# Gathering P V in two blocks of four key chunks a half, and a one-operand join of the partial maxima

## What was changed

P V is gathered in two blocks of four key chunks (32 matmuls each, after units 20 and 4) and no longer in four of two. The sums of P stay behind the gather after unit 20. The counts of the semaphore `gathered` follow. The partial maxima are stored unnegated, the two parts of a row side by side, and a reduction over one operand joins and negates them.

```diff
-        PER = U // 4
+        BLOCKS = 2
+        PER = U // BLOCKS
+        CHUNKS = KC // BLOCKS
         GATHER_AT = 5
-        SUM_STEP = 2
+        SUM_STEP = 1
         BEFORE_SUMS = SUM_STEP * PER + GATHER_AT
...
-        neg_part = [sb(f"neg_part{p}", [P, NB, COLS]) for p in range(2)]
+        part_max = [sb(f"part_max{p}", [P, COLS, NB]) for p in range(2)]
...
-                for kc in range(2 * step, 2 * step + 2):
+                for kc in range(CHUNKS * step, CHUNKS * (step + 1)):
...
-                            gather(i - 1 if r == 0 else i, (r + 3) % 4, 3)
+                            gather(i - 1 if r == 0 else i, (r + 3) % 4, BLOCKS - 1)
...
-                        act.wait_ge(gathered, n * 4 + (kc // 2 - 3))
+                        act.wait_ge(gathered, n * BLOCKS + (kc // CHUNKS - (BLOCKS - 1)))
...
-                    nc.vector.tensor_reduce(neg_part[odd][:, j, col:col + 1], bank[:], mybir.AxisListType.X, ALU.max,
-                                            negate=True).then_inc(m_free, 1)
+                    nc.vector.tensor_reduce(part_max[odd][:, col, j:j + 1], bank[:], mybir.AxisListType.X, ALU.max
+                                            ).then_inc(m_free, 1)
...
-                nc.vector.tensor_tensor(neg_max[:], neg_part[odd][:, 0, :], neg_part[odd][:, 1, :], ALU.min
+                nc.vector.tensor_reduce(neg_max[:], part_max[odd][:], mybir.AxisListType.X, ALU.max, negate=True
                                         ).then_inc(neg_made, 1)
```

More of the change, by code:

```diff
@@ L530, in half @@
                         load_head(g, p, h)
-                    sp.wait_ge(gathered, n * 4)
+                    sp.wait_ge(gathered, n * BLOCKS)
                     load_v(g, p)
@@ L636, in _ @@
             halves(pe, half)
-            gather(NH // 4 - 1, 3, 3)
+            gather(NH // 4 - 1, 3, BLOCKS - 1)
             make_sums(NH - 1, 1)
@@ L672, in take_raw @@
             def take_raw(n, r, turns):
-                act.wait_ge(gathered, n * 4 + 4)
+                act.wait_ge(gathered, n * BLOCKS + BLOCKS)
                 if not early(n, 2):
```

## What the kernel has to compute

```python
def _L0_xattn_ref(q_in, mem, mem_mask, Wq, Wk, Wv, Wo):
    q = _split_heads(q_in @ Wq.T)
    k = _split_heads(mem @ Wk.T)
    v = _split_heads(mem @ Wv.T)
    scores = jnp.einsum('bhqd,bhkd->bhqk', q, k) / jnp.sqrt(jnp.float32(D_HEAD))
    scores = jnp.where(mem_mask, scores, -jnp.inf)
    attn = jax.nn.softmax(scores, axis=-1)
    out = jnp.einsum('bhqk,bhkd->bhqd', attn, v)
    ...
    return out @ Wo.T

x = x + _L0_xattn_ref(_layernorm(x, axis=-1), ctx_1024, mask, Wq, Wk, Wv, Wo)
x = x + _L0_ffn_ref(_layernorm(x, axis=-1), W_r, W_k, W_v, mu_r, mu_k)
```

## Where the time went without the edit

| what | value |
|---|---|
| time, median of 3 runs | 3270.36 us (3266.55 to 3271.11) |
| profiled execution, its time / its span | 3270.64 us / 3268.6 us |
| TensorE busy over the span | 95% |
| busy in 1500.0 to 1526.6 us (about one half): TensorE, VectorE, ScalarE, GpSimd | 26.55, 20.53, 17.38, 25.12 us |
| granted TensorE clock there | 1.00 |
| `combine`, L726, 128x16 in two operands, mean | 587 ns |
| `invert`, L733, reciprocal of 128x16, mean | 244 ns |
| a gather of sixteen matmuls, start to the start of the sums behind it (1518.60 to 1520.34 us) | 1.74 us |

### One profiled run, no edit

The page is one execution under the profiler, slowest core; times in us unless marked ns, Lnnn a source line. Parts: engine busy times, 40 slices in busy tenths (PEclk is TensorE's granted clock), DMA queues, the critical chain, the costliest instruction groups (busy, mean ns, idle before and its releaser), DMA issues. The chain is left out here.

```text
span 3268.6 us, 57485 instructions
## 1 busy us (share of the span) xinstructions
PE 3106.9 (95%) x16048; PEld 2007.7 (61%) x16048; DVE 2185.5 (67%) x3728; ACT 1555.7 (48%) x2955; POOL 1782.6 (55%) x1355
## 2 busy tenths in 40 slices
PE   6999999789999999999999999999984999999998
PEld 5888888545554555445455554454533888888887
DVE  4544454387777777777777777777724677777775
ACT  2222222146666666666566666666652334433442
POOL 0000000059988898889888988898972122222220
PEclk8999999879999999999999999999996999999999
DMA  5555555423231313131313132323203232233221
GB/s 182 206 205 205 193 205 179 155 70 102 67 92 58 100 56 101 56 102 56 101 56 102 56 93 65 96 62 88 70 12 102 77 103 83 71 103 103 78 76 52
DMA packets 212988, 330.23 MB, mean 101 GB/s; under 512 B 43137, under 2 KB 78025, under 8 KB 212873
## 3 DMA queue, kind: packets, MB, share of 16 engines
q1 hardware_dynamic: 212872, 329.07, 32.2%
HBM read 209.20 MB, written 118.10 MB: 100 GB/s over the span
## 5 line engine op out<-in xcount | busy, mean ns | idle before, releaser
L717 DVE TENSOR_REDUCE b_neg_part<-b_m 128x1 f32<-128x512 f32 x2048 | 1256.2, 679 | 455.3 <-PE b_m L608 455.1
L657 POOL TENSOR_TENSOR b_acc<-b_acc,b_prob 128x512 f32<-128x512 f32 x1024 | 1274.3, 1280 | 4.8 <-ACT b_prob L698 4.8
L698 ACT ACTIVATE b_prob<-b_score 128x512 f32<-128x512 f32 x2048 | 1049.0, 623 | 401.4 <-PE b_score L572 367.8
L572 PE MATMUL b_score<-b_q_stack,b_k_stack 99*128 99x512 f32 x2048 | 859.4, 421 | 37.1 <-ACT b_prob L698 30.6
L608 PE MATMUL b_m<-b_k_stack,b_q_stack 97*128 97x512 f32 x2048 | 839.0, 414 | 21.5 <-DMA b_k_stack<-mask_rows 21.3
L572 PEld LDWEIGHTS b_score<-b_q_stack,b_k_stack 99*128 99x128 f32 x2048 | 389.3, 190 | 422.7 <-issue 221.6
L584 PE MATMUL b_out<-b_prob,b_v_in 128*32 128x512 f32 x4096 | 514.6, 622 | 1.2 <-ACT b_prob L698 1.2
L608 PEld LDWEIGHTS b_m<-b_k_stack,b_q_stack 97*128 97x128 f32 x2048 | 397.5, 194 | 121.0 <-DVE b_neg_part L717 44.4
L657 POOL TENSOR_TENSOR b_acc<-b_prob 128x512 f32<-128x512 f32 x256 | 322.6, 1280 | 213.2 <-ACT b_prob L698 213.2
L271 POOL TENSOR_TENSOR a_rstd<-a_variance,a_power 128x4 f32<-128x4 f32 x16 | 16.2, 1011 | 520.4 <-DVE a_variance L321 520.4
L584 PEld LDWEIGHTS b_out<-b_prob,b_v_in 128*32 128x32 f32 x4096 | 109.5, 112 | 253.3 <-issue 183.3
(11 more groups left out here) (85 smaller groups left out, 2838.8 us busy)
## 6 DMA issues: line engine op xcount, KB each, us to landing
b_q_stack<-q_half SPq DMA_DIRECT2D x384, 128.0 KB
b_k_stack<-k_half SPq DMA_DIRECT2D x384, 128.0 KB
q_half<-a_q_out SPq DMA_DIRECT2D x32, 1024.0 KB, 6.1
k_half<-a_k_out SPq DMA_DIRECT2D x32, 1024.0 KB, 5.4
a_x_in<-in_x_dram SPq DMA_DIRECT2D x16, 1024.0 KB, 7.9
a_c_in<-in_ctx_dram SPq DMA_DIRECT2D x16, 1024.0 KB, 5.7
v_rows<-a_v_out SPq DMA_DIRECT2D x64, 256.0 KB, 2.9
b_v_in<-v_rows SPq DMA_DIRECT2D x32, 512.0 KB, 4.3
```

The costliest lines, as they stand in the source:

```text
L572: nc.tensor.matmul(place_bank(n, u)[:], k_stack[p][:, h, kc * P:(kc + 1) * P], q_stack[p][:, r % 2, h, :], start=True, stop=True).then_inc ...
L657: nc.gpsimd.tensor_tensor(total[:, h, :], prob[0][:, h, :] if kc == 1 else total[:, h, :], prob[kc][:, h, :], ALU.add).then_inc(pool_added, 1)
L698: nc.scalar.activation(prob[kc][:, h, :], place_bank(n, u)[:], ACT.Exp).then_inc(read_out, 1)
L717: nc.vector.tensor_reduce(neg_part[odd][:, j, col:col + 1], bank[:], mybir.AxisListType.X, ALU.max, negate=True).then_inc(m_free, 1)
```

## Forecast, written ahead of the run

VectorE was to pace each attention half: 20.5 us busy less about 0.3, plus waits of 5.0 and 2.4, makes 27.4 to 27.6 us. That is 0.95 us more, 60 us over 64 halves: 3330 us, between 3275 and 3365.

## On the chip

The edit cost 1.4% of the run time.

With both parts of the change the kernel takes 3316.08 us (median of four runs, 3314.36 to 3319.11) against 3270.74 us (now a median of four runs too): a ratio of 1.0135, with a 95% interval of 1.011 to 1.016. It is slower by 45 us. The profiled execution took 3314.4 us with a span of 3312.4 us.

A forecast was written before the change was run, and what follows sets the result against it.

The forecast's parts named there:

- Two switches fewer into and out of the gather: In TensorE's attention half, two of four switches at 0.32 us fall away: 0.64 us a half, 41 us over 64 halves.
- TensorE stalls late in each run: Over sixteen pairs VectorE (0.61 us a maximum, TensorE 0.47 a pair) falls back 2.4 us, four banks, so TensorE stalls.
- the rival pace-setter: GpSimd's adds in the attention half: the prediction put them at 25.1 us a half, with room, setting nothing; no chance given.
- VectorE's busy time plus its two waits: Attention half: VectorE 20.5 us busy less about 0.3, plus gather waits of 5.0 and 2.4, together 27.4 to 27.6 us.
- 0.95 us more over 64 halves: Attention stage: each half grows by 0.95 us, 60 us over 64 halves, after the saved switches.
- About 0.3 us less for the join: VectorE's busy time per half falls about 0.3 us if the one-operand combine costs what the same-size reciprocal does.
- The strongest way to the other side: Four banks carry sixteen pairs (closer maxima or short wake-ups), only the switches count: 3229 us; chance of faster 0.16.

## Afterwards

### Why the prediction was right

The direction and the mechanism were right: 3330 us was forecast, in 3275 to 3365, and 3316 us measured. The main cause is that VectorE, at 0.60 us for the maxima of a bank, cannot follow TensorE's pairs (a score matmul and the fill of such a bank) at 0.47 us through a run of sixteen between two gathers, and the lag outgrows the four PSUM banks: an ordinary half of the attention takes 27.42 us instead of 26.41, and 25.94 once the maxima are made shorter.

- *Two switches fewer into and out of the gather save 0.64 us a half.* The price of a switch was right: 0.33 us in a gather of 32, 0.32 in one of sixteen, read from fill to fill. In a half that VectorE paces the saving is no term of the sum. With maxima over half the columns, two blocks beat four by only 0.33 us an ordinary half (25.94 against 26.27); by the traces the rest goes to ScalarE's pace, 0.50 us an exponential, at which the pairs go (0.49 us) through the second half of a long run.
- *TensorE stalls late in each run and then goes at VectorE's pace.* Right, and shown twice: in the changed kernel the pairs at the end of a run stand 0.60 us apart, and with maxima over half the columns 0.49 us, where the whole kernel takes 3241.04 us, 75 us less. GpSimd, the rival pace-setter with 24.9 us of adds in a half of 27.4, had the same work in both.
- *VectorE's busy time plus its two waits make the half: 27.4 to 27.6 us.* Measured 27.42 us, of it 19.7 busy, 5.29 and 2.43 us waiting (20.2, 5.0 and 2.4 were added up, less a little for the window). That the sum fits to 0.1 us is in part luck: the busy time came out lower and the long wait higher.
- *0.95 us more over 64 halves, 60 us.* The mis-sized term is here. From ScalarE's first copy of the sums of P to its last, 63 halves later, 56.0 us were lost, close to it; but 11.1 us came back ahead of them, which the sum left out. The two-operand join of the partial maxima had cost 12.14 us once, at the start of the stage, and the prediction took the old join at its mean of 587 ns in the middle of the stage, where that one long instruction does not show. 56.0 - 11.1 = 44.9 us, and the medians differ by 45.3. With the new join alone, in four blocks, the kernel took 3255.96 us against 3274.45 beside it, ratio 0.9944 (0.9927 to 0.9962).
- *About 0.3 us less for the join.* Close for the mean (587 to 174 ns, 0.41 us), and wrong about what it is worth. The prediction took the two parts of the change as small and large. With the two blocks and the old join the kernel took 4151.06 us: the join then waited 11.6 us in nearly every half for GpSimd's adds. The two parts do not add up; the one-operand join is what makes the two blocks bearable. This was not foreseen, neither in the prediction nor in what was expected of that run (3335 to 3360 us).
- *The strongest way to the other side, 3229 us, if the four banks carry the run.* It needed maxima that follow one another more closely; with those of half the columns it came to 3241.04 us, near that number in part by luck. Against the kernel before, the trace has 13.0 us of the gain ahead of the first copy of the sums, where the join no longer waits, and 15.0 us in the 63 halves, where this rival had 41 us.

The Trainium skill, "SBUF — State Buffer", section "Who interferes with whom", says that a VectorE instruction with two SBUF inputs contends with a GpSimd instruction that reads SBUF, and that `tensor_reduce` never contends on this chip; its section "SBUF: two separate sides" says that whichever of the two starts first has the shared ports for the whole instruction and the other fully blocks. The traces agree: the two-operand join ended with GpSimd's adds (697.05 beside 697.01 us, 1527.67 beside 1527.64), and all 64 reductions took 170 to 188 ns. They differ in one point: the wait lasted through ten adds, not one.

Three things stay open. In the kernel before, the same join at the same point of GpSimd's run mostly waited only for the end of the add that was running (median 586 ns); no run tells why it got in there, and not in two blocks. One difference shows in the traces: in four blocks the ordinary join falls beside a gather (1513.90 us, the gather from 1512.54 to 1514.40), behind which GpSimd soon waits for an exponential, and in two blocks in the middle of a run. Whether that decides was not tried, and the join of 12.14 us, at 684.91, also began beside a gather. The thirteen halves at which the loop of four turns over grew by 0.5 us (means 30.87 and 31.39), and no run tells why. And a ring of more than four banks was not tried, so that it would carry the longer run is argued and not shown.

### What to carry to other kernels

When two engines share a ring of buffers at unequal pace, the slower one catches up in the gaps that other work leaves. The ring has to hold the lag of the longest run between gaps, and fewer, longer gaps can cost more than the switches they save: here they cost 1.0 us a half. Read the largest duration of a group over the whole span, not its mean alone: an instruction that takes 174 ns by itself and once 12 us waits for another engine inside. Where VectorE runs beside a busy GpSimd, an operation with one SBUF operand (here a reduction over interleaved pairs) takes the place of one with two.

### What the runs showed of the hardware

- A VectorE `tensor_tensor` of 128x16 with both inputs in SBUF waited through ten GpSimd adds in a row (11.61 and 12.14 us), and ended when GpSimd ran out of ready adds. In the kernel before and in the two blocks with the old join, the 63 joins that ran beside adds each ended 0.03 to 0.04 us after the end of an add.
- After the 11.42 us in which TensorE stood still, its score and fill matmuls took 0.63 us instead of 0.40. The windows of that kernel, in the columns of the windows above, show the granted clock fall from the full 2.4 GHz to 0.50 of it, the 1.2 GHz level, and stand at the full level again in the last one:

```profile
1512.00:1516.00 4.00, 3.96 (x17) 2.34 (x16) 4.00 (x8) 4.00 (x10) 4.00 (x4) 1.00 0.81 219
1517.00:1528.00 11.00, 0.00 (x0) 0.00 (x0) 11.00 (x2) 0.89 (x2) 10.63 (x9) 0.59 0.10 35
1528.40:1531.40 3.00, 2.86 (x7) 2.10 (x8) 3.00 (x6) 1.23 (x3) 0.47 (x1) 0.50 0.00 0
1534.00:1538.00 4.00, 4.00 (x40) 1.08 (x36) 0.00 (x0) 0.00 (x0) 0.68 (x1) 1.00 0.00 0
```
